# Clamping the growth exponent on ScalarE from the sum in PSUM, in place of totals of delta clamped on GpSimd

### Which function is being tuned?

```python
delta = softplus(xp[..., 0:1] * dt_w[:, 0] + dt_b)
A = -exp(A_log)
def step(h, inp):                      # one chunk of 128 rows
    x_c, d_c, B_c, C_c = inp
    A_bar = exp(d_c[..., None] * A)
    BX = d_c[..., None] * B_c[:, :, None, :] * x_c[..., None]
    log_A_cum = cumsum(log(maximum(A_bar, EPS)), axis=1)
    A_cum = exp(minimum(log_A_cum, LOG_CLAMP))
    A_cum_sh = concatenate([ones_like(A_cum[:, :1]), A_cum[:, :-1]], axis=1)
    wcum = cumsum(BX / maximum(A_cum_sh, EPS), axis=1)     # EPS = 1e-10
    h_chunk = A_cum * wcum / maximum(A_bar, EPS) + h[:, None] * A_cum
    y_c = einsum('bls,blds->bld', C_c, h_chunk) + D_param * x_c
    return h_chunk[:, -1], y_c
y = ys * silu(z);  return y @ out_proj_w.T
```

### What does the change do?

ScalarE makes `room` itself, as Relu(LN_TOP - a * cum) from the summed steps in PSUM, in each slot just ahead of the decay, and the growth factor is exp(LN_TOP - room). The totals go: two matmuls on TensorE, two evacuations by ScalarE and the 16 clamps on GpSimd for each tile. On TensorE the second half of the gate projection (z1) goes from slots 11 and 12 to 12 and 13, and its evacuation on ScalarE from slot 12 to 13. The moments of the norm go from slot 7 to 8 on VectorE and the guess of the norm from slot 8 to 9 on ScalarE.

```diff
@@ step orders
 FRONT_ACT = ("xi0", "xi1", "xiT0", "tap3a", "xiT1", "tap3b", "z0", "xcT", "proj", "xc0", "abs", "exp", "over", "xc1",
-             "square", "ln", "z1", "total0", "total1", "ct")
-FRONT_PE = ("xi0", "xi1", "xiT0", "xiT1", "z0", "proj", "xc0", "xc1", "z1", "total0", "total1", "ct")
+             "square", "ln", "z1", "ct")
+FRONT_PE = ("xi0", "xi1", "xiT0", "xiT1", "z0", "proj", "xc0", "xc1", "z1", "ct")
...
@@ GpSimd
-            def limit_sum(t, s):
-
-                if s == ROOM_POOL[0]:
-                    pool.wait_ge(front_act, at(FRONT_ACT, t, "total1"))
-                user, old = before(t, s, 1)
-                if user is not None:
-                    pool.wait_ge(growth_ready, slot_at(user, old))
-                stand(pool)
-                nc.gpsimd.tensor_scalar(room[:, :], total[:, :], limit[:, s:s + 1], 0.0,
-                                        ALU.min, ALU.max).then_inc(limited, 1)
...
-                elif s == 8 and more2:
+                elif s == 9 and more2:
                     pool.wait_ge(norm_dve, at(NORM_DVE, t.shift(2), "var_eps"))
...
                     turn(t, s, more, more2)
-                    if s + 2 < NS and s + 2 in ROOM_POOL:
-                        limit_sum(t, s + 2)
-                    if more and s + 2 >= NS and s + 2 - NS in ROOM_POOL:
-                        limit_sum(nxt, s + 2 - NS)
                     if s + 3 < NS:
                         limit_step(t, s + 3)
...
@@ ScalarE
-            def front_total(t, h):
-                prev = t.shift(-1)
-                if prev is not None:
-                    act.wait_ge(growth_ready, slot_at(prev, NS - 1))
-                evacuate(t, f"total{h}", total[:, h * HALF:(h + 1) * HALF], (fbank, ebank)[h][:, :])
...
             def rooms(t, s):
 
-                if s == min(x for x in range(NS) if x not in ROOM_POOL):
-                    act.wait_ge(front_act, at(FRONT_ACT, t, "total1"))
+                act.wait_ge(cum_ready, slot_at(t, s))
                 user, old = before(t, s, 1)
                 if user is not None:
                     act.wait_ge(growth_ready, slot_at(user, old))
-                nc.scalar.activation(room[:, :], total[:, :], ACT.Relu, bias=ln_top, scale=neg_a[:, s:s + 1]).then_inc(room_ready, 1)
+                nc.scalar.activation(room[:, :], cum[s % 2][:, :], ACT.Relu, bias=ln_top, scale=neg_a[:, s:s + 1]).then_inc(room_ready, 1)
 
             def growths(t, s):
 
                 act.wait_ge(decay_ready, slot_at(t, s))
-                if s in ROOM_POOL:
-                    act.wait_ge(limited, room_at(t, s))
-                    nc.scalar.activation(cum[s % 2][:, :], room[:, :], ACT.Exp, scale=pos_a[:, s:s + 1]).then_inc(growth_ready, 1)
-                else:
-                    act.wait_ge(room_ready, room_at(t, s))
-                    nc.scalar.activation(cum[s % 2][:, :], room[:, :], ACT.Exp, bias=ln_top, scale=-1.0).then_inc(growth_ready, 1)
+                act.wait_ge(room_ready, slot_at(t, s))
+                nc.scalar.activation(cum[s % 2][:, :], room[:, :], ACT.Exp, bias=ln_top, scale=-1.0).then_inc(growth_ready, 1)
...
                     if more or s + 2 < NS:
-                        if slot not in ROOM_POOL:
-                            rooms(ahead, slot)
+                        rooms(ahead, slot)
                         decays(ahead, slot)
...
-                    if more2 and s == 8:
+                    if more2 and s == 9:
                         norm_guess(t.shift(2))
...
-                        if s == 12:
+                        if s == 13:
                             front_gate(nxt, 1)
-                        if s == 13:
-                            front_total(nxt, 0)
-                            front_total(nxt, 1)
                         if s == 14:
                             front_ct(nxt)
...
@@ TensorE
             def norm_xnT(t):
-                prev = t.shift(-1)
+                prev, ended = t.shift(-1), t.shift(-3)
                 pe.wait_ge(norm_dve, at(NORM_DVE, t, "xn"))
-                if prev is not None:
-                    pe.wait_ge(front_act, at(FRONT_ACT, prev, "total1"))
+                if ended is not None:
+                    pe.wait_ge(end_dve, at(END_DVE, ended, "x2"))
...
-                nc.tensor.matmul((fbank, ebank)[h][:, :], tri_before[:, :], delta[t.parity][:, h * HALF:(h + 1) * HALF],
-                                 start=True, stop=True).then_inc(front_pe, 1)
...
-                        if s in (11, 12):
-                            front_in(nxt, "z1", DI + HALF, s - 11)
-                        if s == 13:
-                            front_total(nxt, 0)
-                            front_total(nxt, 1)
+                        if s in (12, 13):
+                            front_in(nxt, "z1", DI + HALF, s - 12)
...
@@ VectorE
-                        if s == 7:
+                        if s == 8:
                             norm_moments(t.shift(2))
```

More of the change, by code:

```diff
@@ L78, in row @@
         return self.parity * PARITY_ROWS + self.p * P
-ROOM_POOL = (0, 1, 2, 3, 4, 5, 6, 7, 8, 9, 10, 11, 12, 13, 14, 15)
 AFTER_FRONT = {5: "tap1a", 6: "tap0b", 7: "halo_out", 10: "dt_lin", 11: "under", 12: "log1p", 13: "delta", 14: "dx"}
@@ L95, in slot_at @@
     return tile.n * NS + slot + 1
-def room_at(tile, slot):
-    same = [s for s in range(NS) if (s in ROOM_POOL) == (slot in ROOM_POOL)]
-    return tile.n * len(same) + same.index(slot) + 1
 def ring_at(tile, slot):
@@ L171, in mamba_block @@
         dx = [sb(f"dx{i}", [P, DI]) for i in range(2)]
-        total = sb("total", [P, DI])
         ygT = sb("ygT", [P, KI, P])
@@ L255, in mamba_block @@
         room_ready = sem("room_ready")
-        limited = sem("limited")
         cum_ready = sem("cum_ready")
@@ L534, in start @@
                 limit_step(t, 1)
-                limit_sum(t, 0)
                 skip(t)
-                limit_sum(t, 1)
                 limit_step(t, 2)
@@ L808, in start @@
                 front_gate(t, 1)
-                front_total(t, 0)
-                front_total(t, 1)
                 decay_once(t)
+                rooms(t, 0)
                 decays(t, 0)
                 growths(t, 0)
+                rooms(t, 1)
                 decays(t, 1)
@@ L1038, in end_attn, with end_qT @@
                     last.then_inc(end_pe, 1)
-            def end_qT(t, turned_in=None, summed_in=None):
+            def end_qT(t, turned_in=None):
                 if turned_in is not None:
                     pe.wait_ge(norm_act, at(NORM_ACT, turned_in, "xnT"))
-                if summed_in is not None:
-                    pe.wait_ge(front_act, at(FRONT_ACT, summed_in, "total1"))
                 pe.wait_ge(end_act, at(END_ACT, t, "q"))
@@ L1144, in body @@
                         if s == 0:
-                            end_qT(prev2, nxt if more else None, t)
+                            end_qT(prev2, nxt if more else None)
                         if s == 1:
@@ L1314, in front_delta @@
                     dve.wait_ge(step_ready, slot_at(earlier, NS - 1))
-                    dve.wait_ge(front_pe, at(FRONT_PE, earlier, "total1"))
                     dve.wait_ge(carry_logs, carry_at(earlier))
```

### Where does the old version spend its time?

The page is one execution under the profiler, slowest core; times in us unless marked ns, Lnnn a source line. Parts: engine busy times, 40 slices in busy tenths (PEclk is TensorE's granted clock), DMA queues, the critical chain, the costliest instruction groups (busy, mean ns, idle before and its releaser), DMA issues. The chain is left out here.

```text
span 5698.1 us, 66627 instructions
## 1 busy us (share of the span) xinstructions
PE 5579.6 (98%) x16152; PEld 2641.1 (46%) x16152; DVE 5337.9 (94%) x7057; ACT 3731.3 (65%) x4615; POOL 2463.4 (43%) x2139
## 2 busy tenths in 40 slices
PE   8999999999999999999999999999999999999998
PEld 3444444444444444444444444444444444444443
DVE  7999999999999999999999999999999999999997
ACT  5666666666666666666666666666666666666664
POOL 3444444444444444444444444444444444444443
PEclk9999999999999999999999999999999999999998
DMA  2212112122121121221211212212112122121120
GB/s 70 19 14 19 18 18 19 17 16 20 15 19 18 15 21 17 16 20 15 19 18 15 20 15 18 20 15 19 17 16 21 15 18 20 15 19 17 16 19 12
DMA packets 158545, 106.68 MB, mean 19 GB/s; under 512 B 121024, under 2 KB 121024, under 8 KB 158016
## 3 DMA queue, kind: packets, MB, share of 16 engines
q1 hardware_dynamic: 158016, 100.71, 19.3%
HBM read 42.63 MB, written 16.78 MB: 10 GB/s over the span
## 5 line engine op out<-in xcount | busy, mean ns | idle before, releaser
L496 POOL TENSOR_SCALAR room<-total,limit 128x1024 f32<-128x1024 f32 x1024 | 1190.5, 1163 | 3140.1 <-DVE conv L1266 498.0
L754 ACT ACTIVATE decay<-cum,neg_a 128x1024 f32<-128x1024 f32 x1024 | 1137.5, 1111 | 1451.5 <-PE cum L1068 1445.4
L1078 PE MATMUL state<-sources,tri_upto 128*128 128x512 f32 x4096 | 1955.0, 600 | 60.6 <-DVE term L1415 60.6
L1068 PE MATMUL cum<-step,tri_before 128*128 128x512 f32 x4096 | 1925.0, 592 | 0.1
L1415 DVE SCALAR_TENSOR_TENSOR term<-state,crow,decay 128x1024 f32<-128x1024 f32 x1024 | 1313.3, 1283 | 220.1 <-PE state L1078 208.8
L1425 DVE TENSOR_TENSOR acc<-acc,term 128x1024 f32<-128x1024 f32 x1024 | 1347.5, 1316 | 0.2
L1402 DVE SCALAR_TENSOR_TENSOR sources<-cum,brow,dx 128x1024 f32<-128x1024 f32 x1024 | 1306.0, 1275 | 7.5 <-ACT cum L770 7.5
L1068 PEld LDWEIGHTS cum<-step,tri_before 128*128 128x128 f32 x4096 | 773.6, 190 | 951.0 <-issue 933.3
L770 ACT ACTIVATE cum<-room,pos_a 128x1024 f32<-128x1024 f32 x1024 | 1143.6, 1117 | 98.3 <-POOL room L496 85.4
L1078 PEld LDWEIGHTS state<-sources,tri_upto 128*128 128x128 f32 x4096 | 747.7, 190 | 910.5 <-issue 847.0
L485 POOL TENSOR_SCALAR step<-delta,limit 128x1024 f32<-128x1024 f32 x1024 | 1144.5, 1118 | 43.3 <-DVE delta L1317 43.3
(11 more groups left out here) (127 smaller groups left out, 3643.1 us busy)
## 6 DMA issues: line engine op xcount, KB each, us to landing
hfirst<-hrows SPq DMA_DIRECT2D x496, 64.0 KB, 3.9
xt<-in_x SPq DMA_DIRECT2D x64, 256.0 KB, 2.8
hrows<-term SPq DMA_DIRECT2D x1024, 4.0 KB, 1.7
xres<-in_x SPq DMA_DIRECT2D x64, 256.0 KB, 2.8
out_x<-xres SPq DMA_DIRECT2D x64, 256.0 KB, 2.2
gate_last<-gate SPq DMA_DIRECT2D x512, 0.5 KB, 2.1
hrows<-hrows SPq DMA_DIRECT2D x64, 64.0 KB, 2.3
win<-in_w_in SPq DMA_DIRECT2D x2, 1024.0 KB, 9.1
```

The lines of the kernel that those rows point to most:

```text
L496: nc.gpsimd.tensor_scalar(room[:, :], total[:, :], limit[:, s:s + 1], 0.0, ALU.min, ALU.max).then_inc(limited, 1)
L754: nc.scalar.activation(decay[s % 4][:, :], cum[s % 2][:, :], ACT.Exp, scale=neg_a[:, s:s + 1]).then_inc(decay_ready, 1)
L1068: last = nc.tensor.matmul(cum[s % 2][:, cols], tri_before[:, :], step[s % 2][:, cols], start=True, stop=True)
L1078: last = nc.tensor.matmul(state[:, cols], tri_upto[:, :], source[s % 2][:, cols], start=True, stop=True)
```

### How fast was the old version?

| | before |
|---|---|
| time, median of 3 | 5702.53 us (5701.85 to 5705.2) |
| profiled execution, time / span | 5699.83 / 5698.1 us |
| TensorE (PE) busy | 5579.6 us, 98% |
| VectorE (DVE) busy | 5337.9 us, 94% |
| ScalarE (ACT) busy | 3731.3 us, 65% |
| GpSimd (POOL) busy | 2463.4 us, 43% |
| granted TensorE clock | 0.995 |

### What happened to the run time?

New time over old: 0.9981, so close to no change.

| | after |
|---|---|
| time, median of 16 | 5692.85 us (5689.89 to 5701.84); before, beside it: 5703.72 us (16 runs) |
| ratio to before | 0.9981, 95% interval 0.9973 to 0.9988 |
| profiled execution, span | 5691.3 us |
| TensorE busy | 5476.4 us, 96% |
| VectorE busy | 5247.9 us, 92% |

What follows compares the result with a forecast made beforehand. TensorE was taken to set the pace, VectorE close behind, with the end set locally behind slot 11. Per tile -1.72 + 1.72 + about 0.1 us gave +6 us, so 5703 us, between 5635 and 5775 us.

Steps and rivals of the forecast that it cites:

- TensorE loses 1.72 us a tile: On TensorE, the two matmuls of the totals go, worth about 1.72 us of a tile, 110 us over 64 tiles.
- Two clamps ahead of the logarithm make VectorE's log1p about 1.0 us late: On ScalarE, two clamps of about 2.1 us against 1.0 us of margin make log1p about 1.0 us late.
- VectorE's 0.80 us wait for the state: Behind slot 11, what an earlier TensorE could give VectorE, at most 51 us in all; the late log1p eats it.
- TensorE waits about 1.7 us more in slot 14 for VectorE's term: In slot 14, TensorE waits about 1.7 us more for its term instead of saving the matmul time.
- The shorter add of slot 14 gives nothing: The 2.42 us add beside GpSimd's skip should shorten, but behind it TensorE is not waiting.
- The sum is +0.1 us a tile, +6 us, so 5703 us: Over a tile, -1.72 + 1.72 + about 0.1 us, that is +6 us: no change, 5703 us.
- within 0.2%: For the whole kernel's time, the outcome band of a change within 0.2%, given 0.25.
- The rival: ScalarE's burst from slot 7 to 11 delays growth factors, VectorE's sources wait another 1 us a tile: about 5770 us; slower 0.39.

### Why was the prediction wrong by a little, and right on the tile?

The main cause of the outcome, that 110 us of TensorE work vanished and only 10.9 us of time came back: the regular tile (one of the 64 chunks, worked in 16 slots) did not change, 87.51 us before and 87.52 us after, because ScalarE's clamps delay VectorE by what the shorter TensorE slots would have given. With the logarithm moved ahead of the clamps the tile was 87.09 us, and without clamps on ScalarE and without totals it was 86.45 us. With the two matmuls put back into the changed kernel as unused work it took 5688.7 us against 5692.85 us, so their removal is worth nothing there. The small gain came from outside the regular tile: TensorE's waits behind a branch fell from 14.6 to 1.2 us in the two profiles. What makes them come and go is not shown.

1. *TensorE loses 1.72 us a tile.* Right: its busy time in a tile fell by 1.69 us, from 86.74 to 85.05.

2. *Two clamps ahead of the logarithm make VectorE's log1p about 1.0 us late, and that eats VectorE's 0.80 us wait for the state.* Right in its sum, and off in its parts. log1p starts 0.82 us later, at 2930.64 us in place of 2929.82, in tiles that begin 0.09 us apart. Only 0.42 us of it is its own wait for the logarithm. `under`, VectorE's step of softplus a slot earlier, waits 0.33 us, and VectorE's slot 10 starts later for a reason that I had left out: the small evacuation of the projection stands on ScalarE behind growth factor 10, which now has a clamp ahead of it, and TensorE waits 0.25 us for it. The term behind log1p came out at 2931.84 in place of 2931.90. With the logarithm and `over` (ScalarE's step for `under`) moved ahead of the clamps, and not one operation less on ScalarE, the kernel took 5660.01 us (ratio 0.9937, 0.9921 to 0.9954) and the tile 87.09 us, so the order alone is 0.43 us of a tile. The kernel before without the totals' matmuls and evacuations and with the second half of the gate projection (z1) one slot later, as in the change, has no clamp on ScalarE; GpSimd's clamps read zeros there. It took 5633.85 us (ratio 0.9890, 0.9874 to 0.9907), with a tile of 86.45 us. Of the 0.64 us between these two tiles TensorE's wait of 0.25 us for the evacuation is one part; the rest was not taken apart, and the norm's moved steps are in it too.

3. *TensorE waits about 1.7 us more in slot 14 for VectorE's term.* Right in kind and too large: the wait went from 0.47 to 1.73 us, 1.26 us more. Another 0.25 us is the wait for the projection's evacuation. VectorE runs without a gap from the log1p of slot 11 to that term. How large this wait is matters, as the clock below shows.

4. *The shorter add of slot 14 gives nothing.* Right as far as the trace tells: it fell from 2.42 to 1.22 us, VectorE's busy time in a tile from 83.30 to 81.80 us, and the tile kept its length. The Trainium skill, page "SBUF — State Buffer", section "SBUF: two separate sides", says that VectorE's operation with two SBUF inputs and one of GpSimd take turns at a shared port pair, the later one being held for the whole of the other. The trace agrees: the add, with both inputs in SBUF, took 2.42 us beside GpSimd's 2.36 us skip, while term and sources, with one input in PSUM, stay at 1.28 us beside it.

5. *The sum is +0.1 us a tile, +6 us, so 5703 us.* This is the step that failed. The regular tile's +0.01 us was near it, but I summed only a regular tile and took the others as fixed. Of before's time 19.2 us lie in tiles longer than the median, and 12 of these have TensorE idle for 0.6 to 2.3 us in slot 0 behind a branch, 14.6 us together. After the change one such wait of 1.0 us and one of 0.2 us are left, 13.4 us less, and three tiles in place of one have a fall of TensorE's clock, at about 1.7 us each, 3.4 us more. The excess is 8.8 us: 10.4 us less. With 0.6 us more in the regular tiles, 4.1 us more in the first two and about 1 us less at the end that comes to the 6.8 us between the two profiled spans, within rounding. The medians are 10.9 us apart, so about 4 us of the gain lie outside what this one pair of profiles can tell. The ratio of 0.9981 lies in the band "within 0.2%", to which I gave only 0.25, and the forecast of no change did not hold. Why the waits behind the branch went is open. In the kernel before they keep a distance of eight tiles: eight of them are in every eighth tile, and the other four each in the tile behind one of these. In the kernel without totals and with z1 late, five of nine are twelve tiles apart. So they seem to follow the place in the program, which any added or removed instruction shifts. They do not follow from the missing matmuls alone: that kernel has 12.2 us of them, and the changed kernel with the two matmuls kept has 1.7 us.

6. *The rival: ScalarE's burst also delays the sources by 1 us.* It delays one by 0.48 us, in slot 9, and there VectorE's next term still waits 0.32 us for TensorE's state, so this delay is covered there.

What I did not see at all is what the other part of the change was doing. Moving z1, the second half of the gate projection, one slot later is no tidying up: with the clamps on ScalarE and z1 left early the kernel took 5762.66 us, 1.1% slower than before. 0.46 us of each tile are slot 11's longer TensorE work, and in 24 of 61 tiles 1.69 us more are TensorE's clock, which fell to 0.50 behind a wait of 2.00 us in slot 14. With two unused matmuls filling that wait the same kernel took 5723.2 us. In the changed kernel the wait is 1.73 us in 56 of 61 tiles and none of those shows the low clock; of the five tiles with 1.9 to 2.1 us three do. So the change as a whole is three things: clamps on ScalarE that cost 20 us (5723.2 against 5702.85 us, with the matmuls kept and z1 early; the moved norm steps and the missing evacuations and GpSimd clamps are in that number), a move of z1 that gives 34 us back (5688.7 us, with the unused matmuls a slot later too), and a removal of matmuls that gives nothing (5692.85 us). If anything the removal costs: the three falls of the clock are about 5 us, and the kernel with the two matmuls has none of them.

### What carries over to other kernels?

An engine at 98% busy is not the bound of every slot: ask of each piece of work that goes away which wait ends last behind it, and whether the next engine in line runs gapless from there. What is added to an engine with 35% idle time should go behind the operations that another engine is waiting for, not ahead of them: the order alone was worth 0.43 us a tile here. And when work is taken off TensorE, look at how long its longest wait has become and at the granted clock behind it, since the idle time can cost more than the work did.

### What did the runs show of the hardware?

A wait of 2.00 us between busy stretches was enough for TensorE's clock to fall to 1.2 GHz for about 3.4 us, in 46 of 61 tiles of one kernel (three of them with waits of 2.2 to 2.4 us) and in 24 of 61 of another, at a price of 1.69 us a time. The fall is not tied to that slot or that wait: in the kernel before, one tile has it in slot 0, behind the 2.27 us that TensorE stood at a branch, and is 91.53 us long. Taking 110 us of work away made a kernel 57 us slower, and putting it back as dead work made another about 40 us faster. The length of the wait alone does not decide: in the kernel with 24 of them waits of 2.20, 2.35 and 2.38 us and 34 waits of 2.00 us were not followed by a fall. The Trainium skill, page "TensorE: Matmul & The Clock Gate", section "Part 1: The HAM clock gate", says that the gate knows two levels only, half and full; the rows agree, with 0.50 inside the stretch and 1.00 around it.

In some tiles TensorE stood for up to 2.3 us behind a branch of its program while all its inputs were there. The number of such waits changed from kernel to kernel, from 12 to 2. In one kernel they kept a distance of eight tiles, in another five of nine one of twelve, which points to the place in the program. No run moved the branch by itself, so this is not shown.
